# Two transformer layers on one core: one written-out sequence of blocks in place of four stages

### What does this kernel compute?

```python
x = x + attn0(layernorm(x)); x = x + ffn0(layernorm(x))     # x: [1, 2048, 128] f32
x = x + attn1(layernorm(x)); x = x + ffn1(layernorm(x))

def attn(x):          # 16 heads of 8, causal; attn1: the same from W_q, W_k, W_v, W_o and plain rotary angles
    q, k, v = split_heads(x @ w_qkv)
    theta = pos * INV_FREQ * exp(log_scale)[head]
    q, k = rotate(q, cos(theta), sin(theta)), rotate(k, cos(theta), sin(theta))
    scores = where(causal, q @ k.T / sqrt(8), -inf)
    return (softmax(scores) @ v) @ w_o

def ffn0(x): return gelu(x @ binarize(w1).T + b1) @ binarize(w2).T + b2     # hidden 512
def ffn1(x): return (silu(x @ wg.T) * (x @ wu.T)) @ wd.T                    # hidden 384, int weights / 127
```

### Which lines change?

The stages and their loop are gone. `plan()` lays all work of both layers out as positions in one sequence, without a loop. A unit is one block of queries of one layer with 4 heads; units come in the order of `ORDER`. Each position has at most one step of maxima, one of exponentials and one product with the values; beside them stand side jobs (normalise, transpose, project, feed-forward, the next block's q and k). The first exponentials of a unit come at least 5 positions behind its last maxima. Scores, maxima and side jobs take their PSUM banks from two rings: 3 banks for scores and half of the side jobs, 2 pairs of banks for maxima and the other half. There is room for the probabilities of 3 steps, not 4. The weights of q and k are laid out so that the projection gives them transposed, with the pair partner in a second matmul; VectorE multiplies with cosine and sine, GpSimd adds and splits into 3 bf16 terms, and 12 DMAs put 6 rows of terms in place, where maxima had 4 before and the scores 6. Steps of up to 256 columns take two heads of the two pairs in one bank and one instruction. The row maximum goes in as two bf16 terms, not three. The product with the values is issued for all columns at once, behind both pairs of scores and maxima. GpSimd also normalises, makes most of the angles and prepares the weights.

```diff
-LEAD = 20
-HEAD = STEPS - LEAD
 LAG = 2
-NSLOT = 16
-S_BANKS, E_BANKS, O_BANK, X_BANK = 0, 4, 6, 7
-TURNING = (4, 5, 7)
+MROW = PARTS * DH
+ORDER = [(0, 0), (0, 1), (0, 2), (0, 3), (1, 1), (1, 2), (1, 3), (1, 0)]
+UNITS = [(l, b, g) for l, b in ORDER for g in range(NG)]
+STEPS = [(n, t) for n, (l, b, g) in enumerate(UNITS) for t in range(TPB * (b + 1))]
+LEAD = 5
+PRSTEPS = 3
+GATES = 1
+FIXED = {
+    -1: [("stats", 0, 0), ("angle", 0, 0), ("norm", 0, 0, 0), ("sin", 0, 0), ("xt", 0, 0, 0), ("angle", 0, 1),
+         ("cos", 0, 0), ("q", 0, 0), ("k", 0, 0), ("qs", 0, 0), ("ks", 0, 0), ("v", 0, 0), ("kload", 0, 0),
+         ("qload", 0, 0), ("sin", 0, 1), ("cos", 0, 1), ("stats", 0, 1), ("norm", 0, 1, 0), ("angle", 0, 2),
+         ("angle", 0, 3)],
+    0: [("xt", 0, 1, 0)],
+    1: [("q", 0, 1), ("qs", 0, 1), ("qload", 0, 1)],
+    3: [("k", 0, 1), ("ks", 0, 1), ("kload", 0, 1)],
+    4: [("v", 0, 1), ("sin", 0, 2), ("sin", 0, 3)],
...
+E_REST = {54}
+FIRST_PREP1, FIRST_FFN = 60, 28
+def plan():
+    side = defaultdict(list)
+    for p, jobs in FIXED.items():
+        side[p] += jobs
+    m_at, e_at, pv_at, rest = {}, {}, {}, set(E_REST)
+    m_end, e_end = {}, {}
+    free = 26
+    late_k = False
+    waiting = []
+    p = mi = ei = 0
+    last = len(STEPS)
+    while ei < last or waiting or p < max(side):
+        if mi < last:
+            m_at[p] = STEPS[mi]
+            n, t = STEPS[mi]
+            mi += 1
+            if t == TPB * (UNITS[n][1] + 1) - 1:
+                m_end[n] = p
+                side[p].append(("msplit", n))
+                side[p + 1].append(("maxt", n))
+        if ei < last and p not in rest:
+            n, t = STEPS[ei]
+            if n in m_end and p >= m_end[n] + LEAD:
+                e_at[p] = STEPS[ei]
+                pv_at[p + LAG] = STEPS[ei]
+                ei += 1
+                if t == TPB * (UNITS[n][1] + 1) - 1:
+                    l, b, g = UNITS[n]
+                    side[p + LAG].append(("keep", n))
+                    side[p + LAG + 1].append(("out", n))
+                    if g == NG - 1:
+                        e_end[l, b] = p
+                        side[p + LAG + 2].append(("at", l, b))
+                        side[p + LAG + 3].append(("proj", l, b))
+                        waiting.append((p + LAG + 3, "ffn", l, b))
+                        if (l, b) == (0, 3) and late_k:
+                            side[p + 1].append(("kload", 1, 2))
+        for todo in list(waiting):
+            at, what, l, b = todo
+            if at > p or free > p or p < (FIRST_FFN if what == "ffn" else FIRST_PREP1):
+                continue
+            if what == "prep" and b == 3 and (0, 3) not in e_end:
+                continue
+            waiting.remove(todo)
+            if what == "ffn":
+                side[p].append(("norm", l, b, 1))
+                side[p + 3].append(("xt", l, b, 1))
+                side[p + 4].append(("up", l, b, 0))
+                side[p + 5].append(("up", l, b, 1))
+                rest |= {p + 4, p + 5}
+                side[p + 7].append(("down", l, b))
+                if l == 0:
+                    waiting.append((p + 8, "prep", 1, b))
+                free = p + 6
+            else:
+                side[p].append(("norm", l, b, 0))
+                side[p + 3].append(("xt", l, b, 0))
+                side[p + 4] += [("q", l, b), ("qs", l, b), ("qload", l, b)]
+                side[p + 6] += [("k", l, b), ("ks", l, b)]
+                if b != 2 or (0, 3) in e_end:
+                    side[p + 6].append(("kload", l, b))
+                else:
+                    late_k = True
+                side[p + 7].append(("v", l, b))
+                free = p + 8
+        p += 1
+    return side, m_at, e_at, pv_at, range(-1, max(max(side), max(pv_at)) + 1)
...
-                def product(g, s, half):
-                    b, kt, q0 = exp_step(s)
-                    mid = q0 + P * ((BLK - q0) // P + 1) // (2 * P) * P
-                    lo, hi = ((q0, mid), (mid, BLK))[half]
-                    if half == 0:
-                        if kt == 0:
-                            wait_for(pe, o_kept, g * NB + b)
-                            wait_for(pe, v_loaded, g * NB + (b + 1))
-                        wait_for(pe, e_done, g * (4 * STEPS) + 4 * (s + 1))
-                        if kt >= TPB * b:
-                            wait_for(pe, masked, g * NT + (kt + 1))
-                    last_half = 1 if mid < BLK else 0
-                    if half <= last_half:
-                        for j in range(HG):
-                            last = pe.matmul(PS[VW * j:VW * (j + 1), O_BANK, lo:hi], VG[:, kt, j, :],
-                                             PR[:, (4 * s + j) % NSLOT, lo - q0:hi - q0],
-                                             start=(kt == 0 and half == 0), stop=(kt == TPB * (b + 1) - 1))
-                        if half == last_half:
-                            last.then_inc(pv_done, 1)
-                def step(g, s, prev, nxt):
-                    at = beside(g, s, nxt)
-                    scores(g, s, 0, prev)
-                    scores(g, s, 1, prev)
-                    if at:
-                        maxima(*at, (0,))
-                    ago = (g, s - LAG) if s >= LAG else (prev, STEPS + s - LAG) if prev is not None else None
-                    if ago:
-                        product(*ago, 0)
-                    scores(g, s, 2, prev)
-                    scores(g, s, 3, prev)
-                    if at:
-                        maxima(*at, (1,))
-                    if ago:
-                        product(*ago, 1)
...
+        def split(eng, link, job):
+            kind, l, b = job
+            no = TERM_NO[kind][job]
+            t, s = T12[kind], SPL[kind]
+            if no >= 1:
+                before = previous(TERM_NO[kind], job)
+                eng.wait_ge((q_loaded if kind == "qs" else k_loaded)[before[1:]], 16 * 2 * PARTS)
+            eng.wait_ge(m_read, M_USE[kind[0], l, b] + 1)
+            link(eng.tensor_tensor(t[:, 0, :], t[:, 0, :], t[:, 1, :], ALU.add))
+            eng.tensor_copy(s[:, 0, :], t[:, 0, :]).then_inc(terms[kind], 1)
+            eng.wait_ge(terms[kind], 3 * no + 1)
+            link(eng.tensor_tensor(t[:, 1, :], t[:, 0, :], s[:, 0, :], ALU.subtract))
+            eng.tensor_copy(s[:, 1, :], t[:, 1, :]).then_inc(terms[kind], 1)
+            eng.wait_ge(terms[kind], 3 * no + 2)
+            eng.tensor_tensor(s[:, 2, :], t[:, 1, :], s[:, 1, :], ALU.subtract).then_inc(terms[kind], 1)
...
+            def load_rows(kind, dst, which, term_of, done):
+                no = TERM_NO[kind][(kind,) + which]
+                for term in range(3):
+                    sp.wait_ge(terms[kind], 3 * no + term + 1)
+                    for n in range(PARTS):
+                        if term_of[n] == term:
+                            for e in range(2):
+                                at = HALF * e + DH * n
+                                sp.dma_start(dst[at:at + DH, :, :], SPL[kind][HALF * e:HALF * (e + 1), term, :])\
+                                  .then_inc(done, 16)
...
+            def e_bank(use):
+                if use >= E_BANKS:
+                    pe.wait_ge(e_read, use - E_BANKS + 1)
+                return E_BANK0 + use % E_BANKS
+            def m_bank(use):
+                if use >= 2:
+                    pe.wait_ge(m_read, use - 1)
+                return 2 * (use % 2)
+            def product(n, t):
+                l, b, g = UNITS[n]
+                kt, q0 = exp_step(n, t)
+                w = BLK - q0
+                if kt == 0 and n >= 1:
+                    pe.wait_ge(o_kept, n)
+                if kt % TPB == 0:
+                    pe.wait_ge(e_read, E_USE["v", l, kt // TPB] + 1)
+                pe.wait_ge(e_read, exps_done((n, t)))
+                if (n, t) in DIAG_NO:
+                    pe.wait_ge(masked, DIAG_NO[n, t] + 1)
+                slot = STEP_NO[n, t] % PRSTEPS * HG
+                for j in range(HG):
+                    v = VC * (HG * g + j)
+                    s, at = (slot + j % 2, w * (j // 2)) if exp_merged(n, t) else (slot + j, 0)
+                    last = pe.matmul(PS[32 * j:32 * (j + 1), O_BANK, q0:BLK], VX[:, l, kt, v:v + 32],
+                                     PR[:, s, at:at + w], start=(kt == 0), stop=(kt == TPB * (b + 1) - 1))
+                last.then_inc(pv_done, 1)
...
+            def project_qk(job):
+                kind, l, b = job
+                bank = m_bank(M_USE[job])
+                pe.wait_ge(xt_kept, XT_NO["xt", l, b, 0] + 1)
+                if l == 0:
+                    pe.wait_ge(wqk_ready, 1)
+                else:
+                    pe.wait_ge(w_kept, 1)
+                for n in range(2):
+                    last = pe.matmul(PS[:, bank + n, :], WQK[:, l, (0, 2)[kind == "k"] + n, :], XNT[:, :],
+                                     start=True, stop=True)
+                last.then_inc(m_full, 1)
...
```

(176 more changed lines are left out.)

1429 lines of the change are left out of this document (616 added, 813 removed).

### What did one profiled run look like?

One profiled execution on the slowest core, in us unless ns is written; L12 is line 12 of the kernel. 1 busy time (PEld: TensorE's weight loads), 2 busy tenths in 40 slices (PEclk: granted clock), 3 DMA queues, 4 the chain that ended last, 5 costly groups with the idle time before them and its releaser, 6 DMA issues.

```text
span 1142.8 us, 26910 instructions
## 1 busy us (share of the span) xinstructions
PE 1021.6 (89%) x9253; PEld 405.2 (35%) x9253; DVE 850.9 (74%) x1212; ACT 740.9 (65%) x1539; POOL 188.9 (17%) x424
## 2 busy tenths in 40 slices
PE   1766999999999899998976689999899998999988
PEld 1541233333333233334654323333223332333346
DVE  7789687995898588854578879788756986886153
ACT  2751477785877587775457237787646775878852
POOL 4430101211020102012033210112110201121000
PEclk9875599998999799989998659999958998999989
DMA  3121010200111020000002201021101110100001
GB/s 97 29 57 29 11 27 23 58 21 21 39 38 30 11 58 20 2 2 1 1 1 57 57 1 24 16 58 30 28 5 39 39 30 15 55 21 2 2 1 38
DMA packets 36572, 31.12 MB, mean 27 GB/s; under 512 B 4960, under 2 KB 36320, under 8 KB 36448
## 3 DMA queue, kind: packets, MB, share of 16 engines
q1 hardware_dynamic: 35632, 29.31, 9.7%
q10 hardware_dynamic: 816, 0.08, 0.1%
HBM read 2.76 MB, written 1.05 MB: 3 GB/s over the span
## 4 chain that ended last, share of the span: by engine, by line
PE 74%; DVE 11%; ACT 8%; issue 5%; DMA 1%; ACTq 0%; SPq 0%; POOLq 0%; POOL 0%; DVEq 0%
PE ps L604 27%; PE ps L586 17%; PE ps L558 13%; DVE max_parts L728 6%; ACT work L837 5%; PE ps L562 4%; PE ps L1064 3%; PE ps L1074 2%; PE ps L687 2%; PE ps L671 1%; PE ps L616 1%; PE ps L1016 1%; DVE x_norm L349 1%; ACT q_and_k_all L860 1%; DVE ln_var L328 1%
## 5 line engine op out<-in xcount | busy, mean ns | idle before, releaser
L837 ACT ACTIVATE work<-ps 128x512 f32<-128x512 f32 (+3 forms) x1280 | 606.4, 533 | 281.0 <-PE ps L586 268.0
L728 DVE TENSOR_REDUCE max_parts<-ps 128x2 f32<-128x1024 f32 (+3 forms) x640 | 655.9, 1059 | 154.0 <-PE ps L562 136.3
L604 PE MATMUL ps<-work,v_group 128*32 128x256 f32 (+1 forms) x4864 | 382.5, 389 | 1.3 <-POOL work L946 1.3
L586 PE MATMUL ps<-q_group,k_group 64*128 64x512 bf16 (+3 forms) x1280 | 265.7, 374 | 27.1 <-issue 13.1
L558 PE MATMUL ps<-q_and_k_group_max 32*128 32x512 bf16 (+3 forms) x1280 | 245.4, 382 | 35.6 <-DVE max_parts L728 33.3
L586 PEld LDWEIGHTS ps<-q_group,k_group 64*128 64x128 bf16 x1280 | 72.6, 93 | 275.1 <-ACT work L837 192.5
L946 POOL TENSOR_SCALAR_AFFINE_SELECT work<-work 128x512 f32<-128x512 f32 x128 | 81.8, 639 | 424.3 <-ACT work L837 424.0
L604 PEld LDWEIGHTS ps<-work,v_group 128*32 128x32 f32 x4864 | 98.4, 111 | 117.9 <-issue 90.0
L558 PEld LDWEIGHTS ps<-q_and_k_group_max 32*128 32x128 bf16 x1280 | 60.7, 92 | 180.0 <-DVE max_parts L728 87.0
L562 PE MATMUL ps<-causal_b,ident_b 128*128 128x128 bf16 x512 | 78.1, 238 | 0.0
L687 PE MATMUL ps<-ident_b,work 128*128 128x128 bf16 x512 | 45.0, 268 | 16.4 <-ACT work L903 16.4
(11 more groups left out here) (129 smaller groups left out, 582.9 us busy)
## 6 DMA issues: line engine op xcount, KB each, us to landing
q_and_k_group_max<-q_and_k_all SPq DMA_DIRECT2D x128, 64.0 KB, 2.0
k_group<-q_and_k_all SPq DMA_DIRECT2D x64, 128.0 KB, 2.4
q_group<-q_and_k_all SPq DMA_DIRECT2D x32, 256.0 KB, 2.5
q_group<-neg_max_rows SPq DMA_DIRECT2D x128, 3.0 KB
x_res<-in_L_attn_x SPq DMA_DIRECT2D x4, 256.0 KB, 5.2
out_x<-x_res SPq DMA_DIRECT2D x4, 256.0 KB, 2.3
w_t<-in_L_ffn_w SPq DMA_DIRECT2D x2, 256.0 KB, 5.5
w_qkv_sb<-in_L_attn_w_qkv SPq DMA_DIRECT2D x1, 192.0 KB, 4.6
```

Of the source, the lines that this page charges most:

```text
L586: pe.matmul(PS[:, turning_bank(s, "exp", j), 0:BLK - q0], K2[rows, j, kt * P:(kt + 1) * P], Q2[rows, j // 2, BLK * b + q0:BLK * (b + 1)], ...
L604: last = pe.matmul(PS[VW * j:VW * (j + 1), O_BANK, lo:hi], VG[:, kt, j, :], PR[:, (4 * s + j) % NSLOT, lo - q0:hi - q0], start=(kt == 0 an ...
L728: dve.tensor_reduce(MX[:, c, q, 2 * pair:2 * pair + 2], PS[:, S_BANKS + 2 * pair:S_BANKS + 2 * pair + 2, 0:w], AX.X, ALU.max)\
L837: act.activation(PR[:, e % NSLOT, 0:BLK - q0], PS[:, turning_bank(s, "exp", j), 0:BLK - q0], ACT.Exp, scale=SCALE).then_inc(e_done, 1)
```

### How fast was the old version?

| | |
|---|---|
| median of 3 runs | 1133.09 us (1127.52 to 1138.73) |
| the profiled execution's own time | 1144.57 us |
| its span | 1142.8 us |
| TensorE matmul busy | 1021.6 us (89%) |
| VectorE busy | 850.9 us (74%) |
| ScalarE busy | 740.9 us (65%) |
| GpSimd busy | 188.9 us (17%) |
| mean granted TensorE clock | 0.895 of full |
| chain that ended last | PE 74%, DVE 11%, ACT 8%, issue 5% |

### Did it help?

The kernel now needs 5.9% more time.

The changed kernel takes 1199.69 us (median of 4 runs, 1196.69 to 1202.89) against 1135.91 us of the kernel before (1127.52, 1133.09, 1138.73 and 1284.78). The ratio is 1.0588, 95% interval 1.0514 to 1.0662; like every ratio here it compares fast runs alone and leaves out slow ones, as the one of 1284.78. It is 64 us slower; the forecast was 970 us.

The account below looks back on a forecast made before the run. It took three engines as nearly level in the steps, with VectorE's 2.43 us hiding most of TensorE's saving. Steps 790, side work 95, start 60 and tail 25 gave 970 us, range 900 to 1,060.

Parts of the forecast that it names:

- 790 us of steps: Attention steps: two layers of steps at the second layer's pace, 2 x 395 = 790 us.
- 95 for side work between them: Between steps: half of the 220 us TensorE is busy in start, middle and tail, less what hides under VectorE, 95 us.
- 60 for the start: Opening: 60 us against 97 before, for block 0 alone must be ready.
- 25 for the tail: End of the kernel: a tail of 25 us, against 58 before.
- VectorE's two maxima of 1,217 ns make 2.43 us, and hide a saving of TensorE: 512-column steps: VectorE's 2.43 us hides most of TensorE's some 40 us at full clock; it counts only where the clock falls.
- The one piece gives back some 40 us of TensorE's time: Product with values: 4 matmuls a step in place of 8, 10 to 15 ns back per matmul, some 40 us.
- GpSimd's work there as a risk: Opening: a start of 60 us expected, though GpSimd now splits and makes angles.
- The strongest way to slower: Steps: less probability room, three shared banks, values behind both maxima pairs; 0.6 us more in 320 steps, 1,160 us; slower 0.09.

### Why was the prediction wrong?

The forecast was 970 us and faster; the kernel takes 1199.7, 64 us more than the 1135.9 before. The forecast added up four terms: 790 us of steps, 95 for side work between them, 60 for the start and 25 for the tail. In the trace of the changed kernel they are 789, 292, 84 and 32. The term that failed is the side work: it is 197 of the 230 us that the sum is short. Of the 292 us, some 100 were shown by a run without the feed-forward parts; the rest was located in the trace and not taken apart. The 789 us hide a second error, the undivided product, which cost 35 us.

As a whole, what lay outside the steps shrank from 289 to 116 us, and the steps with what now stands between them grew from 853 to 1081.

**A cause of the slowdown that was shown, 35 of the 64 us: the product with the values as one whole piece, with three banks for the scores.** The kernel before had three banks too, but half a product stood behind each pair of heads. The changed kernel takes scores and maxima of one pair of heads, the same of the other pair, and then the whole product. With three banks the fourth scores of a step wait until ScalarE has emptied the bank of the first; in one wide step they started 1.13 us behind the first scores (665.72 and 666.85), maxima and a whole product of 1.0 us followed, and the step took 2.67 us. With the product put back into two halves between the pairs, and nothing else changed, a wide step took 2.24 us and the kernel 1164.4 us, 35 less, though TensorE then spends 376 us on the products in place of 319; its waits for ScalarE before wide scores fell from 53 to 16 us. With the whole piece kept, but the maxima of both pairs ahead of the second scores, so that they fill the wait, a wide step took 2.45 us and the kernel 1170.6. With the whole piece moved between the pairs it stayed at 1200.0, for the cycle stays the same: two pairs still follow each other without it. No run changed the number of banks.

**The main cause that the expected gain is missing: side work put between the steps takes at least its own full time.** The sum priced it at 95 us, half of the 220 us that TensorE was busy outside the steps, less what hides under VectorE. The steps of the changed kernel stand 292 us above the price of steps without a side job, more than the whole 220. Without the two feed-forward parts alone the kernel took 1099.8 us, 100 less, while TensorE lost 97 us of busy time: about one for one. There was little room to hide in, since TensorE was busy for 380 of 395 us in the steps of the second layer before. And each engine takes its list in order: while the down matmuls ran, 4.6 us for one block, ScalarE stood for 5.0 and VectorE for 3.3 us. In stages the same parts seem no dearer, though no run compares them: in the kernel before, 134 us lay between the two layers' steps, with one feed-forward part and the preparation of a layer in them, and 47 us behind the last. Of the other 195 us above the quiet price, 103 lie in the first 48 steps, where TensorE, in the changed kernel, waited 27 us for GpSimd's masks and 10 for its rounding of the maxima; no run takes them apart.

Point by point:

- *Steps of both layers 790 us.* This took twice a window of 395 us that leaves out a part of the second layer's steps; from first to last scores they took 428 us, and those of both layers 853. The quiet steps of the changed kernel sum to 789 us, but this agreement is chance. With halves they sum to 713: the change also made a step cheaper (below), and the one piece took that away. Only 35 of these 76 us show in the kernel's time, as the excess of positions with side jobs, and of their neighbours, grows when the steps get shorter.
- *VectorE's two maxima of 1,217 ns make 2.43 us, and hide a saving of TensorE.* This step failed: it took the mean duration for the distance between two instructions. In the changed kernel two wide maxima together last 2.36 us, start to end, and four exponentials of some 600 ns last 2.06 us, not 2.39: the next one starts before the one in front has ended. From start to start it is 1.13 to 1.14 us for maxima and 0.48 to 0.50 for exponentials, so two maxima need 2.26 us and four exponentials some 1.95. In the changed kernel's step of 2.67 us neither engine was the bound, and what TensorE waited for counted in full. With halves VectorE takes its wide maxima 1.13 to 1.14 us apart without a break (from 845.8 to 853.7 us and from 855.4 to 869.0), so at 2.24 us a step it has no idle time left: for that kernel the forecast had named the right engine, at a price 0.17 us too high. By the Trainium skill (ScalarE: Activation LUTs, "Step-by-step: what each stage is for") ScalarE's stages are pipelined and pass one element per cycle, 0.833 ns, which makes 427 ns of 512 by estimate; the trace has 479 ns from start to start.
- *The one piece gives back some 40 us of TensorE's time.* It gave 64 against the kernel before (all products: 382.5 to 318.8 us busy) and 57 against the halves, and the kernel lost 35 by it all the same: TensorE's waits for ScalarE before wide scores, and behind them ScalarE's and VectorE's own, ate it up.
- *Start 60 us, tail 25.* They are 84 and 32. In the start TensorE stood once for 29.9 us until the transfers had put the split terms of q in place; no run tested what that costs. Behind the start the first 48 steps take 228 us, 116 at the quiet price. The forecast saw GpSimd's work there as a risk. With the weights' preparation and six splits moved to VectorE the kernel took 1196.7 us, 3 less: one wait of TensorE, 11.5 us, went to VectorE's list, and a position of 22 us in which TensorE turns weights and projects k and v between sparse steps stayed as it was.
- *The strongest way to slower* named the banks, the piece behind both pairs and the room for only three steps of probabilities. The banks together with the undivided piece were the right mechanism; it was given 0.6 us in each of 320 steps and little chance. Measured are 0.43 us in a wide step and 35 us in all. The place behind both pairs is not part of it, and the room for probabilities doesn't show: of ScalarE's 238.3 idle us before wide exponentials, 236.2 ended with a matmul of the scores. No run changed that room.

What stays open: the kernel with halves is still 27 us above the one before in the same series (1164.4 against 1137.0, ratio 1.022). Its quiet steps are not slower than those before (16 steps of the last block of the first layer, where nothing disturbs them, take 38.4 us, 40.3 before), so this should lie in the opening and the side jobs; no run took it apart. Up to 312 us the granted clock is 0.73 and 0.76 in the changed kernel's windows and 0.82 up to 97 us and 0.92 in the first layer's steps before. That may be part of it, and was not tested.

### What carries over to other kernels?

Side work can hide only under idle time of the engine that does it, so sum the busy time of the busiest engine over both kinds of work first; where it is at 96% in the steps, work moved between them comes out of a stage and goes into the steps at its own price. Where a ring has fewer buffers than a step fills, put other work between every two groups of fills, since a wait at the last fill with one long piece behind it is paid once a step; to move the long piece whole from one place to another changed nothing here, to split it over both places or to fill the wait with other work did; a piece that is cheaper for its own engine can cost more than it saves. Take the rate of an engine from start to start of neighbouring instructions, not from the mean duration.

### What did the runs show of the hardware?

- Durations overlap on ScalarE and VectorE: exponentials of 512 columns last about 600 ns and start 0.48 to 0.50 us apart when nothing holds them; maxima over 1024 columns last 1,217 ns and start 1.13 to 1.14 us apart.
- Two matmuls of 64 rows and fewer on different rows of the array run together: a pair of 512 columns takes 0.22 to 0.23 us of TensorE, from start to start. An f32 matmul with 128 rows and 512 columns stands in the trace twice, 0.43 us apart, and takes 0.86 (at 811.08, 811.51 and 811.94 us in the changed kernel). Between scores with 64 rows and maxima with 32 rows the kernel before needed 0.32 us (763.04 to 763.36), and the changed kernel, with both in tiles of 64, 0.22 (665.72 to 665.94). That is some 0.2 us a step, as much as lies between the 2.24 us of a wide step with halves and the 2.42 before. The Trainium skill (TensorEngine Tiling (Array Packing), "Tiling Modes", Key Properties) says that changing the tiling mode drains TensorE; the trace is in line with that, at 0.1 us each time.
- In the changed kernel 22 of the 319 steps had a mean granted clock of 0.52 or less, the level of 1.2 GHz, 13 of them in the first 312 us, where TensorE was busy for 171 of 228 us. The seven steps beside the down matmuls had a mean between 0.51 and 0.76. The mean over the kernel barely moved, 0.895 before and 0.885 after.
